# The two narrowest lags of a Toeplitz convolution: one fp32 product or three split fp32r products

## The edit

The branch for c >= `SPLIT` is removed from `duo_product`. Lags 5 and 6 now take the same three fp32r products as the others, and the last of them closes the accumulation. `SPLIT` still sets the order of the products, and `negative` (half-width blocks, 512 columns) stays in fp32.

```diff
@@ duo_product(h, c)
-                    if c >= SPLIT:
-                        return nc.tensor.matmul(dst, xf_of(i * PG + k)[:, h, cols], lags(wf, 2 * k + h, c, duos),
-                                                start=False, stop=(c == CH - 2))
                     for t, (w, v) in enumerate(((wh, xh), (wl, xh), (wh, xl))):
                         last = nc.tensor.matmul(dst, v[:, xs, h, cols], lags(w, (2 * k + h) % 4, c, duos),
-                                                start=(c == 0 and t == 0), stop=False)
+                                                start=(c == 0 and t == 0), stop=(c == CH - 2 and t == 2))
                     return last
```

## What the kernel has to compute

```python
y = irfft(rfft(u, 2 * L) * rfft(K, 2 * L))[..., :L]      # causal convolution of each channel with its kernel K
x = x + (y + u * D[:, None]) * (t < length)               # first residual step
h = gelu(einsum('bct,bch->bht', x * cmask, W_sess[sid]) + b_sess[sid])
x = x + (einsum('bht,hs->bst', h, W2) + b2) * (t < seq_len)
```

## The kernel as it stood

| | before |
|---|---|
| time, median of two runs | 411.14 us |
| profiled execution: time, span | 410.99 us, 409.2 us |
| TensorE matmuls busy | 388.9 us (95%), 2178 instructions |
| TensorE weight loads busy | 256.6 us (63%), 2178 instructions |
| VectorE, ScalarE busy | 310.4 us (76%), 237.7 us (58%) |
| granted TensorE clock, mean | 0.996 of full speed |
| fp32 products of 128 columns (L930) | 240 instructions in the largest group, 39.6 us busy |

### One profiled run, no edit

How to read it: one execution, slowest core, us unless ns; L and a number is a source line. 1 busy time by engine, 2 the same in 40 slices (tenths; PEclk the granted TensorE clock), 3 DMA queues, 4 the chain that set the end, 5 groups by cost and what they waited for, 6 DMA issues and landing times.

```text
span 409.2 us, 6631 instructions
## 1 busy us (share of the span) xinstructions
PE 388.9 (95%) x2178; PEld 256.6 (63%) x2178; DVE 310.4 (76%) x580; ACT 237.7 (58%) x328; POOL 127.3 (31%) x163
## 2 busy tenths in 40 slices
PE   2599999999999999999999999998999999999994
PEld 1478778878887887888788878873323333233331
DVE  6898769797877977877878876452777777877876
ACT  5965653755656647537556543533576666666562
POOL 6301001032112012011101201231567667666665
PEclk9989999999999999999999999999999999999999
DMA  5588969879889789899897897936489999999984
GB/s 113 165 255 272 299 205 319 269 194 345 231 238 327 218 253 307 227 287 270 235 321 236 224 339 214 291 70 167 129 291 263 274 292 271 267 288 285 276 285 175
DMA packets 94288, 102.13 MB, mean 250 GB/s; under 512 B 9142, under 2 KB 78014, under 8 KB 94254
## 3 DMA queue, kind: packets, MB, share of 16 engines
q1 hardware_dynamic: 61694, 85.55, 70.2%
q10 hardware_dynamic: 32560, 16.16, 14.4%
HBM read 67.77 MB, written 33.85 MB: 248 GB/s over the span
## 4 chain that ended last, share of the span: by engine, by line
PE 85%; ACT 4%; ACTq 3%; DMA 3%; DVE 2%; issue 2%; DVEq 0%
PE ps_y L933 34%; PE ps_y L1010 15%; PE ps_t L1018 14%; PE ps_y L930 7%; PE ps_y L939 7%; PE ps_t L875 6%; DMA xin<-in_x 2%; ACTq L493 1%; ACTq L235 1%; PE ps_k L882 1%; ACT L503 1%; DMA xc<-xin 1%; ACT L515 1%; DVE z L856 1%; ACT mag L515 1%
## 5 line engine op out<-in xcount | busy, mean ns | idle before, releaser
L933 PE MATMUL ps_y<-wh,xh 128*128 128x384 f32 (+2 forms) x320 | 110.1, 344 | 0.0
L605 ACT ACTIVATE wf<-ps_y,cols 128x512 f32<-128x512 f32 x128 | 77.6, 688 | 54.1 <-PE ps_y L1010 54.0
L933 PE MATMUL ps_y<-wl,xh 128*128 128x384 f32 (+2 forms) x320 | 104.8, 327 | 0.0
L933 PE MATMUL ps_y<-wh,xl 128*128 128x384 f32 (+2 forms) x320 | 104.4, 326 | 0.0
L482 POOL TENSOR_TENSOR z<-z,xc 128x512 f32<-128x512 f32 x63 | 80.0, 1270 | 45.0 <-DVE z L856 44.9
L520 ACT COPY xf<-ps_t 128x1024 f32<-128x1024 f32 x28 | 28.5, 1017 | 96.4 <-PE ps_t L875 96.4
L457 POOL TENSOR_TENSOR wb<-ws,cols 64x128 f32<-64x128 f32 x64 | 30.9, 482 | 154.8 <-DVE xin L785 104.7
L856 DVE SCALAR_TENSOR_TENSOR z<-ps_t,b_col,tmask 128x512 f32<-128x512 f32 x64 | 47.7, 747 | 31.7 <-PE ps_t L1018 31.7
L781 DVE TENSOR_TENSOR wl<-wf,wh 128x896 fp32r<-128x896 f32 x62 | 68.8, 1116 | 1.9 <-ACT wh L551 1.5
L742 DVE TENSOR_TENSOR xl<-xf,xh 128x1024 fp32r<-128x1024 f32 x30 | 37.0, 1234 | 38.4 <-ACT xh L529 38.0
L1010 PE MATMUL ps_y<-xc,wb 64*128 64x512 f32 x256 | 63.9, 615 | 1.7 <-DMA xc<-xin 1.0
(11 more groups left out here) (147 smaller groups left out, 319.2 us busy)
## 6 DMA issues: line engine op xcount, KB each, us to landing
wf<-kr SPq DMA_DIRECT2D x31, 1024.0 KB, 8.4
xcd<-xin SPq DMA_DIRECT2D x126, 128.0 KB, 5.9
out<-z SPq DMA_DIRECT2D x31, 512.0 KB, 5.3
xc<-xcd SPq DMA_DIRECT2D x30, 512.0 KB, 4.3
xin<-in_x ACTq DMA_DIRECT2D x116, 128.0 KB, 5.8
xin<-in_x SPq DMA_DIRECT2D x12, 128.0 KB, 3.1
wf<-kr SPq DMA_DIRECT2D x4, 256.0 KB, 4.4
ws<-in_L_cond_W_sess SPq DMA_DIRECT2D x2, 256.0 KB, 4.2
```

The lines of the kernel that those rows point to most:

```text
L605: nc.scalar.activation(hid[:, k % 4, b, :], ps_h[:, k % 2, b, :], ACT.Gelu, bias=cols[:, k // 2, b:b + 1]).then_inc(hid_done, 1)
L933: last = nc.tensor.matmul(dst, v[:, xs, h, cols], lags(w, (2 * k + h) % 4, c, duos), start=(c == 0 and t == 0), stop=False)
```

## Forecast, written ahead of the run

The prediction took TensorE to bound the kernel where the change acts: 0.66 us of loads in place of 0.44 us, 0.22 us more a channel, 64 times, 14 us, moving 411 to 425 us, range 416 to 432.

## Timing with the edit

Change in run time: +2.8%.

The changed kernel takes 422.64 us (median of two runs, 422.40 to 422.89) against 411.14 us: ratio 1.0276, interval 1.0231 to 1.0322, so about 11.5 us slower. The profiled execution took 422.89 us, its span is 421.1 us.

What follows compares the result with a forecast made beforehand.

Steps and rivals of the forecast that it cites:

- TensorE bounds the stage, so each pass is paid in full: Convolution stage, about 21 to 277 us: TensorE is always busy, so a channel's TensorE cost is paid in full, 64 times.
- The load, not the stream, sets the pace of the new products: Six added fp32r products of 128 columns: each waits for its weight load, 0.11 us, rather than streaming in 0.06 us.
- Six times 0.11 us, 0.66 us in place of 0.44 us: Lags 5 and 6 of each channel: six loads replace four fp32 passes, 0.22 us more a channel, 14 us in all.
- the loads would overlap each other: New narrow products: load columns overlap, products go at 0.06 us, saving 5 us, ending at 406 us; no separate chance given.
- narrow fp32r would fall back to the fp32 pace: New narrow products: 0.22 us each, 1.32 us a channel, 56 us more, 467 us; chance 6%.

## Looking back

### Why the prediction was right, and which term was too large

- **The cause, as measured.** The kernel became 11.5 us slower because every channel now makes six TensorE passes of 128 columns in place of four, and behind the first an fp32r pass that narrow takes 0.11 us, the time of a 128-column weight load, where its columns alone would stream in 0.06 us. With 64 stationary columns in place of 128 in five of the six products (and so half of their output rows left out), the time fell from 422.64 to 408.97 us and the passes went every 0.06 us; with 64 streamed columns in place of 128 (half of the output columns left out) it stayed at 422.66 us. With the third of the three products left out, so four fp32r passes a channel, it was 410.34 us, the time of the kernel before.
- **TensorE bounds the stage, so each pass is paid in full: held, less 0.9 us.** TensorE is busy for all of 90 to 150 us in both kernels. But over the stage the kernel before was idle for 0.6 us behind a DMA and 0.3 us behind VectorE; in the changed kernel these waits are gone. "In full" missed that.
- **The load, not the stream, sets the pace of the new products: held.** It was worked out from two durations, 188 ns for a load of 128 columns and 134 ns for one of 64: 54 ns for 64 columns, hence 0.11 us for 128. The first is a load of fp32r and the second one of fp32; in the run with 64 stationary columns the fp32r loads of 64 columns lasted 0.13 to 0.14 us too, so the comparison was fair. The starts of the loads in the changed kernel are 0.11 us apart. The Trainium skill, in "TensorE: Matmul & The Clock Gate", section "LDWEIGHTS (loading the stationary operand)", gives a load's time as its columns divided by 1.2 in ns, and says that contraction rows do not count; 128 columns would be 107 ns, an estimate by that figure. The trace agrees in the distance between loads, 0.11 us, while a single load lasts 188 ns in it; and loads of 128 columns but 64 rows, in the second stage of the kernel before, last 186 ns. The Trainium skill, on the same page, section "Back-to-back issue gap", gives about 81 ns a matmul for sustained pairs of load and matmul at 128 streamed columns; here the fp32r pairs went at 0.11 us, and the measurement decides.
- **Six times 0.11 us, 0.66 us in place of 0.44 us: the term that was too large.** Expected were 0.22 us a channel and 14 us in all. The channels are worked on in pairs. In the second channel of a pair the narrow products follow fp32r products of 256 columns, and the six took 0.62 us, because the first of them finds its load done: it ran under the 256 columns streamed before, and the next product follows after 0.06 us. That channel costs 0.18 us more. In the first channel they follow half-width fp32 products, and it costs 0.23 us more (0.72 us before and 0.95 us after, counted from the first narrow product to the second of the 384-column products behind them). Together 32 x 0.41 = 13.1 us, and less the 0.9 us of idle time that is gone, 12.2 us; the stage grew by 12.3 us. The time came to 422.6 us, 11.5 us more, and what is left of the difference lies within the spread of the two runs before (409.8 to 412.48 us). Forecast were 425 us, in a range of 416 to 432 us.
- **The ways to another outcome.** That the loads would overlap each other, so that the products stream at 0.06 us and the time falls to 406 us, did not happen; that pace was seen only with loads of 64 columns. That narrow fp32r would fall back to the fp32 pace of 0.22 us a product (467 us) did not happen either: the second product starts 0.06 or 0.16 us after the first, and the others are 0.11 to 0.12 us apart.

What was not varied is the fp32 pass of before. In its trace six fp32 passes of 512 columns start from 277.7 to 279.9 us, 2.2 / 5 = 0.44 us apart, and a quarter of that is 0.11 us, as much as a load of 128 columns. So both limits fall together for the old passes. One reading points to the stream: in the second channel the first fp32 pass of 128 columns, whose load ran under the product before, starts at 134.48 us and the next pass at 134.59 us, 0.11 us later, where the first fp32r pass in that place is followed after 0.06 us.

### What to carry to other kernels

Price a small matmul as the longer of two times, the columns it streams and the weight load of the next one, and read both from starts in the trace. Here 128 columns stream in 0.06 us, and a load of 128 columns takes 0.11 us, so the cheaper type bought nothing per pass at 128 columns, and only the number of passes counted: six against four. Splitting one fp32 product into three should pay where the stream is wide enough to cover the loads. For 256 columns an estimate from the traces says so: three fp32r products at 0.12 us are 0.36 us, one fp32 product of two passes, each half of the 0.44 us for 512 columns, is 0.44 us. No run here tried that width.

### What the runs showed that was not expected

- A matmul's duration in the trace seems to hold its wait for its weights (the ends of matmuls are modelled in this profile, so the starts remain the measure). With the load already done, a product of 128 columns lasts 0.22 us; behind an unfinished 128-column load, 0.27 to 0.28 us. With 64 columns streamed, the first lasts 0.19 us and the next ones 0.28 us. A duration that does not fall when the stream gets shorter is a sign that the load is the limit.
- Behind the half-width fp32 products the first fp32r product's load is not hidden. In the timeline of weight loads of the changed kernel it starts at the same time as its matmul (136.43 us):

```profile
135.42 0.20 PEld L936 LDWEIGHTS ps_y<-wf,xf 128*64 128x64 f32 x4 [0.36 <-issue]
136.43 0.19 PEld L930 LDWEIGHTS ps_y<-wh,xh 128*128 128x128 f32 x1 [0.81 <-issue]
```

  The next product starts 0.16 us later (136.59 us), against 0.06 us where fp32r products of 256 columns went before. A change of type is not needed for this: in the kernel before, the fp32 load at the same place is as late (timeline of weight loads; the first matmul there starts at 132.17 us too):

```profile
132.17 0.52 PEld L930 LDWEIGHTS ps_y<-wf,xf 128*128 128x128 f32 x4 [0.81 <-issue]
```

  Why the load does not start during the 0.81 us in which loads rest there was not tried.
- Where TensorE is slower, the rest of the chip was in time: the DMA wait of 0.6 us and the VectorE wait of 0.3 us of the stage before have no counterpart after. The equally slow kernel with 64 streamed columns has no such wait either, while the faster ones do, 1.7 us with the third product left out and 0.3 us with 64 stationary columns, each in one profiled execution.
